# Reciprocals of a recurrence's denominators: from the VectorE instruction to a power of minus one on GpSimd

## The chip, the cores and the metric

One core of one Trainium2 chip. The metric is the device time of one launch in microseconds (us): 456.94 us before, the median of three runs (456.02 to 457.6). TensorE is called PE, VectorE DVE, ScalarE ACT, GpSimd POOL and SyncE SP, as in the profile.

## The reference, cut to what matters

The input is 16 sequences of 128 tokens of 256 channels. Two blocks follow each other, each with a residual:

```
# 1. a recurrence over time, per sequence and channel (keys k = layernorm(x), values v = ctx)
y_t = (e1 * aa + e2 * vt) / (e1 * bb + e2)       # numerator over denominator, for every token and channel
x = x + tanh(g_xattn) * y
# 2. a mixture of 32 experts of width 96, top 8, all experts computed and weighted
h = silu(x_norm @ w_gate.T) * (x_norm @ w_up.T) * routing_weight
x = x + tanh(g_ffn) * (h @ w_down.T)
```

The division in the first block needs one reciprocal for each token and channel: 16 x 128 x 256 of them, which is 16 tiles of 128 partitions x 256 elements.

## The kernel before

**Tiling.** The first block works on pairs of sequences: p = 0 to 7, 256 tokens each, in two halves kh of 128 channels. Channels lie on the partitions and time in the free dimension. The second block works on groups g = 0 to 3 of 512 tokens (two pairs) and on 24 slices j of 128 hidden units (4 of each expert), so 96 units n = 24 g + j. Weights, activations and hidden values are split into two float16 parts (high and low), so each product is three matmuls: `gate_up(n)` is 12 matmuls of 512 columns (L692) and `down(n)` is 6 (L704).

**The path of one pair.** ACT writes exp(k) into F (L264), DVE multiplies by the values (L437; POOL does it for p = 1, L368), a scan on DVE makes the decaying sums G for numerator and denominator together (L444), L449 adds the present token (`dve_sums`), L454 takes the reciprocal of the denominator in place (`dve_inverse`), L458 multiplies numerator, reciprocal and gate (`dve_mix`), and L463 adds the residual (`dve_residual`). PE then transposes (L650), statistics and norm follow on DVE, POOL (the inverse square root by a power, L356, on 128x2 elements), and ACT, and PE transposes back (L658). G is one buffer, used by every pair in turn.

**The path of one unit n.** PE `gate_up` into one of two PSUM buffers; ACT silu (L295); DVE times the up part (`dve_prod`, L512, one of its inputs in PSUM); DVE times the routing weight (`dve_h`, L519, both inputs in SBUF); ACT rounds to float16 (L302); POOL makes the rest (`pool_low`, L373, h_lo); PE `down`. `gate_up(n)` waits until `dve_prod(n-2)` has freed its PSUM buffer, `down(n)` waits for h_lo(n).

**Order.** Each engine has its own list written by hand, and each list is carried out in order. After a prologue that treats pairs 0 and 1, a loop over m = -5 to 95 issues on each engine: PE `gate_up(m+5)`, `down(m)`; ACT h_hi(m+1), silu(m+5); POOL h_lo(m+1); DVE `dve_h(m+2)` first and `dve_prod(m+5)` last. Pairs 2 to 7 are woven into this loop: `base(p)` is the loop index where a pair begins, and `pair_at(m, off)` says that slot m is `base(p) + off`. Scan, sums, inverse, mix of a pair stand in slots base+4 to base+8. The low halves of the weights (L360 on POOL for the first three slices, L506 on DVE for the others) are made in the prologue and in the first 24 units.

**In the prologue** POOL's list is: two inverse square roots, the values of pair 1 (L368), three weight slices (L360), an inverse square root for pair 0's second norm, and two more. DVE's is: scans of pair 0, both sums, both inverses, both mixes, residual, the scans of pair 1, statistics of pair 0, and so on.

Of the kernel before, what the change touches and what calls it, by code (L numbers as in the profile page):

```python
# [7 lines left out]
ALU = mybir.AluOpType  # L8
# [3 lines left out]
P = 128  # L12
# [48 lines left out]
def rwkv_moe_kernel(nc, x, xt, ctx, params, gate_wt, weights, out):  # L61
    with ExitStack() as st:
        def sb(name, shape, dt=F32):
            return st.enter_context(nc.sbuf_tensor(name, shape, dt))
# [4 lines left out]
        def sem(name):  # L69
            return st.enter_context(nc.semaphore(name))  # L70
# [29 lines left out]
        gate_lo = sb("gate_lo", [P, KH, NE], F16)  # L100
        ident = sb("ident", [P, P])
        halfpow = sb("halfpow", [P, PAIR])
        rate, keep = sb("rate", [P, KH]), sb("keep", [P, KH])
        u_used, u_low, c_in = sb("u_used", [P, KH]), sb("u_low", [P, KH]), sb("c_in", [P, KH])
        tg = sb("tg", [P, 2])
# [47 lines left out]
        hh_ready, hl_ready, down_done = sem("hh_ready"), sem("hl_ready"), sem("down_done")  # L153
        evac_ready, out_done = sem("evac_ready"), sem("out_done")
        dve_step = sem("dve_step")


        def base(p):
# [204 lines left out]
        def pool_values(pool, p):  # L363
            pool.wait_ge(ctx_loaded[p], 16)
            for kh in range(KH):
                pool.wait_ge(F_ready, KH * p + kh + 1)
                f = F[:, p % 2, kh]
                nc.gpsimd.tensor_tensor(f[:, PAIR:, 1:], f[:, 0:PAIR, 1:], by_batch(ctxT[:, kh, tokens(p)]),  # L368
                                        ALU.mult).then_inc(kv_ready, 1)

        def pool_low(pool, n):
            pool.wait_ge(hh_ready, n + 1)
            nc.gpsimd.tensor_tensor(h_lo[:, n % SRING, :], hidden[:, n % HRING, :], h_hi[:, n % SRING, :],  # L373
                                    ALU.subtract).then_inc(hl_ready, 1)

        @block.gpsimd
        def _(pool):
            nc.gpsimd.memset(halfpow[:], -0.5).then_inc(consts_set, 1)
            nc.gpsimd.memset(ident[:], 0.0).then_inc(consts_set, 1)
            pool.wait_ge(consts_set, 2)  # L380
            nc.gpsimd.affine_select(out=ident[:], in_=ident[:], compare_op=ALU.not_equal, fill=1.0, base=0,
                                    pattern=[[-1, P]], channel_multiplier=1).then_inc(ident_ready, 1)
            nc.gpsimd.memset(lam[:, :, :, 1:], 1.0)
            nc.gpsimd.memset(lam[:, :, :, 0:1], 0.0)
            nc.gpsimd.memset(F[:, 0, :, :, 0:1], 0.0)
            nc.gpsimd.memset(F[:, 1, :, :, 0:1], 0.0).then_inc(consts_set, 1)
            for p in range(2):
                pool_rsqrt(pool, ve1, rs1, p, var1_ready, rs1_ready)
            pool_values(pool, 1)
            for j in range(POOL_LOW):  # L390
                pool_weight_low(pool, j)
            pool_rsqrt(pool, ve2, rs2, 0, var2_ready, rs2_ready)
            pool_rsqrt(pool, ve1, rs1, 2, var1_ready, rs1_ready)
            pool_rsqrt(pool, ve2, rs2, 1, var2_ready, rs2_ready)
            for m in range(-LEAD, NU):
                if 0 <= m + 1 < NU:
                    pool_low(pool, m + 1)
                if (p := stats_at(m)) is not None:
                    pool_rsqrt(pool, ve1, rs1, p, var1_ready, rs1_ready)
                if (p := pair_at(m, 10)) is not None:  # L400
                    pool_rsqrt(pool, ve2, rs2, p, var2_ready, rs2_ready)
# [44 lines left out]

        def dve_sums(dve, ch, p, kh):
            now = G[:, kh, :, 0:T]
            ch.link(nc.vector.scalar_tensor_tensor(now, now, c_in[:, kh:kh + 1], F[:, p % 2, kh, :, 1:], ALU.mult,  # L449
                                                   ALU.add))  # L450

        def dve_inverse(dve, ch, kh):
            den = G[:, kh, 0:PAIR, 0:T]
            ch.link(nc.vector.reciprocal(den, den))  # L454

        def dve_mix(dve, ch, kh):
            num = G[:, kh, PAIR:, 0:T]
            ch.link(nc.vector.scalar_tensor_tensor(num, num, tg[:, 0:1], G[:, kh, 0:PAIR, 0:T], ALU.mult, ALU.mult))  # L458

# [68 lines left out]
        def _(dve):  # L528
# [26 lines left out]
            for kh in range(KH):  # L555
                dve_sums(dve, ch, 0, kh)
            for kh in range(KH):
                dve_inverse(dve, ch, kh)
            for kh in range(KH):
                dve_mix(dve, ch, kh)  # L560
            dve_residual(dve, 0)
            dve.wait_ge(kv_ready, KH)
            dve.wait_ge(x2_ready, 1)
# [3 lines left out]
            dve_sums(dve, ch, 1, 0)  # L567
            dve_sums(dve, ch, 1, 1)
            dve_shift2(dve, 0)
            dve_inverse(dve, ch, 0)  # L570
            dve_inverse(dve, ch, 1)
            dve_mix(dve, ch, 0)
            dve_mix(dve, ch, 1)
            dve_residual(dve, 1)
            dve_x_low(dve, 0)
            dve_stats1(dve, ch, 2)
# [7 lines left out]
            for m in range(-LEAD, NU):  # L584
# [24 lines left out]
                    dve_sums(dve, ch, p, 0)  # L609
                if (p := pair_at(m, 6)) is not None:  # L610
                    dve_sums(dve, ch, p, 1)
                    dve_inverse(dve, ch, 0)
                if (p := pair_at(m, 7)) is not None:
                    dve_inverse(dve, ch, 1)
                if (p := pair_at(m, 8)) is not None:
                    dve_mix(dve, ch, 0)
                    dve_mix(dve, ch, 1)
                    dve_residual(dve, p)
                if (p := pair_at(m, 10)) is not None:
                    dve_stats2(dve, ch, p)  # L620
# [156 lines left out]
```

## Time and profile before

| what | us |
|---|---|
| median of three runs | 456.94 |
| the profiled execution | 456.1 |
| its span, first to last instruction | 454.3 |
| busy: PE / DVE / ACT / POOL | 400.5 / 341.6 / 183.5 / 135.1 |

The profile names an instruction by its engine, its line (L454) and the tiles it writes and reads, with partitions x elements. A duration is from start to end as the profiler saw it, so that an instruction which is held up after its start looks longer. Idle time is put down to the event that ended it. "The chain that ended last" is followed back from the last instruction, at each step to what released it.

### The profile page before, as it was taken

The numbers are of one execution on the slowest core, as the hardware profiler recorded it, in microseconds if no ns is written. First come the engines' busy times: TensorE is split into PE (matmuls) and PEld (weight loads), VectorE is DVE, ScalarE is ACT, GpSimd is POOL, SyncE is SP. The second block draws the span as 40 slices with busy tenths as digits, with TensorE's granted clock in tenths as the row PEclk, the third lists the DMA queues.
The fourth block names the chain that finished last, engine by engine and source line by source line (L and its number), as shares of the span: only waits on it lengthen the run. The fifth ranks groups of instructions, "written<-read, shape, count | busy, mean of one in ns | idle before, by whom it ended". The sixth has DMA issues, their size and how long they took to land.

```text
span 454.3 us, 5221 instructions
## 1 busy us (share of the span) xinstructions
PE 400.5 (88%) x1936; PEld 187.1 (41%) x1936; DVE 341.6 (75%) x518; ACT 183.5 (40%) x309; POOL 135.1 (30%) x128
## 2 busy tenths in 40 slices
PE   1025979698699999999999999999999999999995
PEld 1012523343244444444444444444444444444442
DVE  5995789689797779889757879799657765555553
ACT  5314663374153653263233562533334222222221
POOL 3601032223133233333233332333322333333223
PEclk9999999899899999999999999999999999999999
DMA  7801452222330001000000001000000010000001
GB/s 258 265 1 35 131 173 78 71 69 69 121 124 2 0 1 47 0 2 0 1 0 1 0 1 48 1 1 0 1 0 1 0 48 1 0 2 0 1 0 46
DMA packets 11449, 18.19 MB, mean 40 GB/s; under 512 B 1184, under 2 KB 7328, under 8 KB 11424
## 3 DMA queue, kind: packets, MB, share of 16 engines
q1 hardware_dynamic: 11136, 17.83, 12.2%
q8 instruction: 15, 0.25, 0.2%
q14 instruction: 10, 0.08, 0.1%
q10 hardware_dynamic: 288, 0.04, 0.0%
HBM read 15.77 MB, written 2.10 MB: 39 GB/s over the span
## 4 chain that ended last, share of the span: by engine, by line
PE 75%; DVE 18%; ACT 3%; issue 2%; DMA 1%; POOL 0%; DVEq 0%; ACTq 0%
PE ps_gu L692 49%; PE ps_acc L704 23%; DVE G L454 3%; DVE G L444 3%; DVE G L449 2%; DVE hidden L519 2%; DVE w_lo L506 2%; DVE G L458 1%; DVE hidden L512 1%; PE ps_b L650 1%; DVE st L406 1%; DMA x_nat<-in_x 1%; PE ps_a L638 1%; DVE xT L463 1%; DVE F L437 1%
## 5 line engine op out<-in xcount | busy, mean ns | idle before, releaser
L373 POOL TENSOR_TENSOR h_lo<-hidden,h_hi 128x512 f16<-128x512 f32 x96 | 113.2, 1180 | 255.2 <-ACT h_hi L302 255.2
L692 PE MATMUL ps_gu<-xn_hi,w_hi 128*128 128x512 f16 x384 | 147.9, 385 | 5.7 <-DVE hidden L512 5.7
L692 PE MATMUL ps_gu<-xn_hi,w_lo 128*128 128x512 f16 x384 | 148.0, 385 | 0.0
L692 PE MATMUL ps_gu<-xn_lo,w_hi 128*128 128x512 f16 x384 | 148.0, 385 | 0.0
L295 ACT ACTIVATE hidden<-ps_gu 128x512 f32<-128x512 f32 x96 | 57.3, 597 | 212.9 <-PE ps_gu L692 212.8
L512 DVE TENSOR_TENSOR hidden<-hidden,ps_gu 128x512 f32<-128x512 f32 x96 | 65.9, 687 | 91.4 <-ACT hidden L295 90.6
L519 DVE TENSOR_TENSOR hidden<-hidden,comb 128x512 f32<-128x512 f32 x96 | 127.9, 1334 | 0.0
L704 PE MATMUL ps_acc<-h_hi,w_hi 128*128 128x512 f16 x192 | 73.0, 380 | 1.3 <-POOL h_lo L373 1.3
L704 PE MATMUL ps_acc<-h_lo,w_hi 128*128 128x512 f16 x192 | 73.0, 380 | 0.0
L704 PE MATMUL ps_acc<-h_hi,w_lo 128*128 128x512 f16 x192 | 72.8, 379 | 0.0
L302 ACT CAST h_hi<-hidden 128x512 f16<-128x512 f32 x96 | 58.6, 611 | 13.5 <-DVE hidden L519 13.5
L692 PEld LDWEIGHTS ps_gu<-xn_hi,w_hi 128*128 128x128 f16 x384 | 38.1, 99 | 51.2 <-issue 10.4
L692 PEld LDWEIGHTS ps_gu<-xn_hi,w_lo 128*128 128x128 f16 x384 | 38.0, 99 | 46.8 <-issue 2.5
L692 PEld LDWEIGHTS ps_gu<-xn_lo,w_hi 128*128 128x128 f16 x384 | 38.1, 99 | 43.4 <-issue 2.4
L704 PEld LDWEIGHTS ps_acc<-h_hi,w_hi 128*128 128x128 f16 x192 | 18.8, 98 | 24.9 <-POOL h_lo L373 2.1
L454 DVE RECIPROCAL G<-G 128x256 f32<-128x256 f32 x16 | 28.0, 1751 | 0.3
L704 PEld LDWEIGHTS ps_acc<-h_hi,w_lo 128*128 128x128 f16 x192 | 18.8, 98 | 22.8 <-issue 0.3
L704 PEld LDWEIGHTS ps_acc<-h_lo,w_hi 128*128 128x128 f16 x192 | 18.8, 98 | 22.6 <-issue 0.3
L356 POOL TENSOR_TENSOR rs<-ve,halfpow 128x2 f32<-128x2 f32 x16 | 11.5, 720 | 53.9 <-DVE ve L415 33.2
L650 PE MATMUL ps_b<-ident,xT 128*128 128x128 f32 x28 | 5.3, 322 | 21.5 <-DVE xT L463 21.4
L444 DVE TENSOR_TENSOR_SCAN G<-lam,F 128x516 f32<-128x516 f32 x16 | 22.8, 1425 | 0.4
L506 DVE SCALAR_TENSOR_TENSOR w_lo<-w_stage,w_hi 128x768 f16<-128x768 f32 x21 | 20.9, 996 | 0.0
(93 smaller groups left out, 233.5 us busy)
## 6 DMA issues: line engine op xcount, KB each, us to landing
w_stage<-in_weights SPq DMA_DIRECT2D x24, 384.0 KB, 3.1
x_nat<-in_x SPq DMA_DIRECT2D x8, 256.0 KB, 4.7
ctxT<-in_ctx SPq DMA_DIRECT2D x8, 256.0 KB, 5.2
xT<-in_xt SPq DMA_DIRECT2D x8, 256.0 KB, 5.4
out_y<-xT SPq DMA_DIRECT2D x8, 256.0 KB, 2.1
gate_w<-in_gate ACTq DMA_DIRECT2D x1, 32.0 KB, 2.8
par<-in_params ACTq DMA_DIRECT2D x1, 4.0 KB, 2.4
```

What stands on the lines that cost most here:

```text
L295: nc.scalar.activation(hidden[:, n % HRING, :], ps_gu[:, n % 2, 0, :], ACT.Silu, scale=GU_UNSCALE).then_inc(silu_ready, 1)
L302: nc.scalar.copy(h_hi[:, n % SRING, :], hidden[:, n % HRING, :]).then_inc(hh_ready, 1)
L356: nc.gpsimd.tensor_tensor(rs[:, p], ve[:, p], halfpow[:].unsqueeze(2), ALU.pow).then_inc(done, 1)
L373: nc.gpsimd.tensor_tensor(h_lo[:, n % SRING, :], hidden[:, n % HRING, :], h_hi[:, n % SRING, :], ALU.subtract).then_inc(hl_ready, 1)
L444: ch.link(nc.vector.tensor_tensor_scan(flat(G[:, kh]), flat(lam[:, kh]), flat(F[:, p % 2, kh]), 0.0, ALU.mult, ALU.add))
L454: ch.link(nc.vector.reciprocal(den, den))
L506: nc.vector.scalar_tensor_tensor(w_lo[:, j, :], w_stage[:, j % WRING, :], WSCALE, w_hi[:, j, :], ALU.mult, ALU.subtract).then_inc(wl_dve, 1)
L512: nc.vector.tensor_tensor(h, h, ps_gu[:, n % 2, 1, :], ALU.mult).then_inc(prod_ready, 1)
L519: nc.vector.tensor_tensor(h, h, comb[:, n // NJ % 2, :], ALU.mult).then_inc(h_ready, 1)
L650: last = nc.tensor.transpose(nat[:, i, kh * P:(kh + 1) * P], xT[:, kh, at:at + T], ident[:])
L692: last = nc.tensor.matmul(ps_gu[:, n % 2, gu, :], w[:, j, col], xx[:, kh, tok], start=(kh == 0 and i == 0), stop=(kh == KH - 1 and i == 2))
L704: last = nc.tensor.matmul(ps_acc[:, m, :], w[:, j, col], h[:, n % SRING, :], start=(j == 0 and i == 0), stop=(j == NJ - 1 and i == 2), ski ...
```

## The change

The reciprocal instruction on DVE (16 times) goes. In its place POOL computes den ** -1 with a TENSOR_TENSOR of the operation `pow`, its second input a constant of -1 broadcast over 128x256 (`minus1`, a new 128x1 tile). DVE's sums now signal POOL with a semaphore `den_ready` and no longer wait for their own end; the mixes wait for POOL's `inv_ready`. On POOL the two powers of pair 0 stand ahead of the three weight slices, those of pair 1 behind the inverse square root of pair 0's second norm. In the loop they stand behind h_lo of slots base+6 and base+7.

```diff
@@ -100,6 +100,7 @@
         gate_lo = sb("gate_lo", [P, KH, NE], F16)
         ident = sb("ident", [P, P])
         halfpow = sb("halfpow", [P, PAIR])
+        minus1 = sb("minus1", [P, 1])
         rate, keep = sb("rate", [P, KH]), sb("keep", [P, KH])
         u_used, u_low, c_in = sb("u_used", [P, KH]), sb("u_low", [P, KH]), sb("c_in", [P, KH])
         tg = sb("tg", [P, 2])
@@ -153,6 +154,7 @@
         hh_ready, hl_ready, down_done = sem("hh_ready"), sem("hl_ready"), sem("down_done")
         evac_ready, out_done = sem("evac_ready"), sem("out_done")
         dve_step = sem("dve_step")
+        den_ready, inv_ready = sem("den_ready"), sem("inv_ready")
 
 
         def base(p):
@@ -368,6 +370,12 @@
                 nc.gpsimd.tensor_tensor(f[:, PAIR:, 1:], f[:, 0:PAIR, 1:], by_batch(ctxT[:, kh, tokens(p)]),
                                         ALU.mult).then_inc(kv_ready, 1)
 
+        def pool_inverse(pool, p, kh):
+            pool.wait_ge(den_ready, KH * p + kh + 1)
+            den = G[:, kh, 0:PAIR, 0:T]
+            nc.gpsimd.tensor_tensor(den, den, minus1[:].unsqueeze(2).broadcast_to([P, PAIR, T]),
+                                    ALU.pow).then_inc(inv_ready, 1)
+
         def pool_low(pool, n):
             pool.wait_ge(hh_ready, n + 1)
             nc.gpsimd.tensor_tensor(h_lo[:, n % SRING, :], hidden[:, n % HRING, :], h_hi[:, n % SRING, :],
@@ -375,6 +383,7 @@
 
         @block.gpsimd
         def _(pool):
+            nc.gpsimd.memset(minus1[:], -1.0)
             nc.gpsimd.memset(halfpow[:], -0.5).then_inc(consts_set, 1)
             nc.gpsimd.memset(ident[:], 0.0).then_inc(consts_set, 1)
             pool.wait_ge(consts_set, 2)
@@ -387,14 +396,22 @@
             for p in range(2):
                 pool_rsqrt(pool, ve1, rs1, p, var1_ready, rs1_ready)
             pool_values(pool, 1)
+            for kh in range(KH):
+                pool_inverse(pool, 0, kh)
             for j in range(POOL_LOW):
                 pool_weight_low(pool, j)
             pool_rsqrt(pool, ve2, rs2, 0, var2_ready, rs2_ready)
+            for kh in range(KH):
+                pool_inverse(pool, 1, kh)
             pool_rsqrt(pool, ve1, rs1, 2, var1_ready, rs1_ready)
             pool_rsqrt(pool, ve2, rs2, 1, var2_ready, rs2_ready)
             for m in range(-LEAD, NU):
                 if 0 <= m + 1 < NU:
                     pool_low(pool, m + 1)
+                if (p := pair_at(m, 6)) is not None:
+                    pool_inverse(pool, p, 0)
+                if (p := pair_at(m, 7)) is not None:
+                    pool_inverse(pool, p, 1)
                 if (p := stats_at(m)) is not None:
                     pool_rsqrt(pool, ve1, rs1, p, var1_ready, rs1_ready)
                 if (p := pair_at(m, 10)) is not None:
@@ -446,14 +463,11 @@
 
         def dve_sums(dve, ch, p, kh):
             now = G[:, kh, :, 0:T]
-            ch.link(nc.vector.scalar_tensor_tensor(now, now, c_in[:, kh:kh + 1], F[:, p % 2, kh, :, 1:], ALU.mult,
-                                                   ALU.add))
-
-        def dve_inverse(dve, ch, kh):
-            den = G[:, kh, 0:PAIR, 0:T]
-            ch.link(nc.vector.reciprocal(den, den))
-
-        def dve_mix(dve, ch, kh):
+            nc.vector.scalar_tensor_tensor(now, now, c_in[:, kh:kh + 1], F[:, p % 2, kh, :, 1:], ALU.mult,
+                                           ALU.add).then_inc(den_ready, 1)
+
+        def dve_mix(dve, ch, p, kh):
+            dve.wait_ge(inv_ready, KH * p + kh + 1)
             num = G[:, kh, PAIR:, 0:T]
             ch.link(nc.vector.scalar_tensor_tensor(num, num, tg[:, 0:1], G[:, kh, 0:PAIR, 0:T], ALU.mult, ALU.mult))
 
@@ -555,9 +569,7 @@
             for kh in range(KH):
                 dve_sums(dve, ch, 0, kh)
             for kh in range(KH):
-                dve_inverse(dve, ch, kh)
-            for kh in range(KH):
-                dve_mix(dve, ch, kh)
+                dve_mix(dve, ch, 0, kh)
             dve_residual(dve, 0)
             dve.wait_ge(kv_ready, KH)
             dve.wait_ge(x2_ready, 1)
@@ -567,10 +579,8 @@
             dve_sums(dve, ch, 1, 0)
             dve_sums(dve, ch, 1, 1)
             dve_shift2(dve, 0)
-            dve_inverse(dve, ch, 0)
-            dve_inverse(dve, ch, 1)
-            dve_mix(dve, ch, 0)
-            dve_mix(dve, ch, 1)
+            dve_mix(dve, ch, 1, 0)
+            dve_mix(dve, ch, 1, 1)
             dve_residual(dve, 1)
             dve_x_low(dve, 0)
             dve_stats1(dve, ch, 2)
@@ -609,12 +619,9 @@
                     dve_sums(dve, ch, p, 0)
                 if (p := pair_at(m, 6)) is not None:
                     dve_sums(dve, ch, p, 1)
-                    dve_inverse(dve, ch, 0)
-                if (p := pair_at(m, 7)) is not None:
-                    dve_inverse(dve, ch, 1)
                 if (p := pair_at(m, 8)) is not None:
-                    dve_mix(dve, ch, 0)
-                    dve_mix(dve, ch, 1)
+                    dve_mix(dve, ch, p, 0)
+                    dve_mix(dve, ch, p, 1)
                     dve_residual(dve, p)
                 if (p := pair_at(m, 10)) is not None:
                     dve_stats2(dve, ch, p)
```

## Rows read from the trace of the kernel before

**Rows 1.** The page: busy time and share of the span, and the chain by engine.
```profile
PE 400.5 (88%) x1936; PEld 187.1 (41%) x1936; DVE 341.6 (75%) x518; ACT 183.5 (40%) x309; POOL 135.1 (30%) x128
...
PE 75%; DVE 18%; ACT 3%; issue 2%; DMA 1%; POOL 0%; DVEq 0%; ACTq 0%
```

**Rows 2.** Windows: stretch, length, busy us (x instructions) of PE PEld DVE ACT POOL, clock, DMA.
```profile
41.60:120.00 78.40, 64.54 (x288) 28.66 (x285) 67.34 (x103) 40.56 (x62) 17.37 (x15) 0.96 0.31 96
120.00:438.00 318.00, 317.83 (x1561) 148.80 (x1562) 235.00 (x345) 124.31 (x212) 97.34 (x87) 0.99 0.04 12
```

**Rows 3.** Groups of instructions: busy us, mean ns | idle before.
```profile
L454 DVE RECIPROCAL G<-G 128x256 f32<-128x256 f32 x16 | 28.0, 1751 | 0.3
...
L378 POOL MEMSET halfpow<- 128x2 f32 x1 | 0.1, 100 | 0.3 <-POOLq L769 0.3
```

**Rows 4.** Single lines on POOL: min/median/max ns, first and last start in us.
```profile
L356 POOL TENSOR_TENSOR rs<-ve,halfpow x16: 690/690/1124, 5.1 to 323.4; 128x2 f32<-128x2 f32 x16
L368 POOL TENSOR_TENSOR F<-F,ctxT x2: 861/1064/1267, 10.5 to 11.7; 128x256 f32<-128x256 f32 x2
L360 POOL TENSOR_TENSOR w_lo<-w_stage,w_hi x3: 2079/2079/2559, 12.5 to 17.1; 128x768 f16<-128x768 f32 x3
L373 POOL TENSOR_TENSOR h_lo<-hidden,h_hi x96: 1151/1157/2030, 58.4 to 447.3; 128x512 f16<-128x512 f32 x96
```

**Rows 5.** Single lines on DVE: min/median/max ns, first and last start in us.
```profile
L454 DVE RECIPROCAL G<-G x16: 1742/1754/1757, 17.7 to 309.7; 128x256 f32<-128x256 f32 x16
L449 DVE SCALAR_TENSOR_TENSOR G<-G,c_in,F x16: 739/752/2008, 13.7 to 305.6; 128x512 f32<-128x512 f32 x16
L519 DVE TENSOR_TENSOR hidden<-hidden,comb x96: 677/1648/1658, 53.7 to 444.6; 128x512 f32<-128x512 f32 x96
L512 DVE TENSOR_TENSOR hidden<-hidden,ps_gu x96: 672/687/690, 47.1 to 441.8; 128x512 f32<-128x512 f32 x96
```

**Rows 6.** Timeline, one collision: start us, us, engine line, operation.
```profile
102.38 1.22 DVE L444 TENSOR_TENSOR_SCAN G<-lam,F 128x516 f32<-128x516 f32 x1
102.53 2.03 POOL L373 TENSOR_TENSOR h_lo<-hidden,h_hi 128x512 f16<-128x512 f32 x1 [3.87 <-ACT h_hi L302]
103.64 1.46 DVE L449 SCALAR_TENSOR_TENSOR G<-G,c_in,F 128x512 f32<-128x512 f32 x1
```

**Rows 7.** Timeline of the prologue, pairs 0 and 1.
```profile
12.52 6.64 POOL L360 TENSOR_TENSOR w_lo<-w_stage,w_hi 128x768 f16<-128x768 f32 x3
13.68 3.99 DVE L449 SCALAR_TENSOR_TENSOR G<-G,c_in,F 128x512 f32<-128x512 f32 x2
17.70 3.54 DVE L454 RECIPROCAL G<-G 128x256 f32<-128x256 f32 x2
21.28 1.00 DVE L458 SCALAR_TENSOR_TENSOR G<-G,tg 128x256 f32<-128x256 f32 x2
22.32 0.69 DVE L463 TENSOR_TENSOR xT<-G,xT 128x512 f32<-128x512 f32 x1
23.11 2.50 DVE L444 TENSOR_TENSOR_SCAN G<-lam,F 128x516 f32<-128x516 f32 x2
...
28.45 3.54 DVE L454 RECIPROCAL G<-G 128x256 f32<-128x256 f32 x2
```

**Rows 8.** The chain that ended last, two pieces of the steady loop: start, us, what.
```profile
130.03 2.59 PE ps_gu L692 x12
132.62 1.29 PE ps_acc L704 x6
```

**Rows 9.** Timeline in the steady loop, around the inverses of pair 4.
```profile
210.19 0.61 ACT L302 CAST h_hi<-hidden 128x512 f16<-128x512 f32 x1
...
210.88 1.16 POOL L373 TENSOR_TENSOR h_lo<-hidden,h_hi 128x512 f16<-128x512 f32 x1 [2.89 <-ACT h_hi L302]
...
214.76 1.16 POOL L373 TENSOR_TENSOR h_lo<-hidden,h_hi 128x512 f16<-128x512 f32 x1 [2.73 <-ACT h_hi L302]
...
217.26 0.38 PE L704 MATMUL ps_acc<-h_hi,w_hi 128*128 128x512 f16 x1
```

## The prediction

> **What bounds the kernel now.** I read the page first: PE is busy for 88% of the span, DVE for 75%, POOL for 30%, and the chain that ended last is PE for 75% and DVE for 18% [rows 1]. Averages hide two regimes, so the windows come next. From 120 to 438 us PE is busy for 317.83 of 318 us: there PE is the bound, and a shorter DVE gives nothing. From 41.6 to 120 us PE is busy for only 64.54 of 78.4 us, DVE for 67.34 [rows 2]; in that stretch (pairs 2 and 3, and the low weights) and in the prologue before 41.6 us DVE sets the pace. The grouped lines give the thing to be moved: 16 reciprocals of 1751 ns, 28.0 us [rows 3]. Eight of them (pairs 0 to 3) stand where DVE is the bound, eight (pairs 4 to 7) where PE is. So the most the removal can give is 8 x 1.75 = 14 us, and only if nothing comes in its place. Then I looked at what POOL asks for a power, and at what DVE does while POOL runs.
>
> **What one power of 128x256 costs.** No row shows one. The nearest is the kernel's own power, on 2 elements a partition: 690 ns in all but disturbed cases [rows 4]. A POOL instruction of nearly no work takes 100 ns (memset of 128x2) [rows 3]. That leaves 590 ns for two elements. How much of it repeats for each element is the whole question, and the new tile has 128 times as many elements.
>
> The lower bound: 690 ns is all set-up, and each further element costs no more than in a product or a difference. From 128x256 (861 ns at best) to 128x768 (2079 ns) [rows 4] that is 1218 / 512 = 2.38 ns an element, so 0.69 + 254 x 0.00238 = 1.29 us. The upper bound: all 690 ns repeat for each two, 128 x 0.69 = 88.3 us. Between: with 100 ns of start and 295 ns for each element, 0.1 + 256 x 0.295 = 75.6 us.
>
> I take 75.6 us. [...] It is nearer to the row than any other reading, though far from certain. I call the power's time D.
>
> **While POOL runs, DVE stops.** The difference h_lo at 102.53 takes 2.03 us instead of 1.16: it started inside a scan that ends at 103.60 and was held until then; the sum that follows at 103.64 took 1.46 instead of 0.75, held by the same h_lo [rows 6]. L519, with both inputs in SBUF, takes 677 ns alone and 1648 in the median, since it usually starts beside h_lo; L512, with one input in PSUM, never exceeds 690; the reciprocal, with one input, never exceeds 1757 [rows 5]. So a DVE operation with two SBUF inputs waits for POOL's running instruction to end, whole. Scan, sums, mix, residual, L519 and L506 are all of this kind. By this a power isn't hidden beside DVE, while the reciprocal itself let POOL pass. The Trainium skill, "SBUF — State Buffer", on the shared port pair, has the same rule: a DVE instruction with two SBUF inputs contends with a GpSimd instruction that reads SBUF, and the one that comes second blocks fully. By that rule the trace agrees; bandwidth sharing instead would stretch both a little and let h(m+3) run inside the long power, which would save one L519 at each.
>
> **Pair 0 (prologue).** Before: sums at 13.68 took 3.99 us for two, as POOL's weight slices (6.64 us from 12.52) ran against them, then 3.54 us of reciprocals, mixes 1.00, residual 0.69, next scan at 23.11 [rows 7]. After: the slices now stand behind the powers, so the sums take 2 x 0.75 [rows 5] and end at 15.2. The powers end at 15.2 + 2D. Then the three slices (3 x 2.08 = 6.24 [rows 4]) meet the mixes and the residual (1.00 + 0.69), all with two SBUF inputs, and alternate with them, 7.9 us together: the scan starts at 23.1 + 2D. What the slices' move saves at the sums and the reciprocals' 3.5 us are used up by the slices' new place: pair 0 costs +2D.
>
> **Pair 1.** The powers follow the sums, the reciprocals go (3.54 us at 28.45, the same form as for pair 0): 2D - 3.5. During them DVE has only a 0.16 us shift to do; the inverse roots queued on POOL behind them (pair 2's first norm, pair 1's second) wait for DVE results that come later anyway.
>
> **Pairs 2 and 3.** DVE is the bound. A power starts when the sum is done and h_lo of that slot is out. Beside it DVE can do only L512 (0.69); next in its list stands L519, which is blocked. Each pair: 2 x (D - 0.69) - 3.5 = 2D - 4.9. Two pairs: 4D - 9.8.
>
> **Pairs 4 to 7.** PE is the bound and has work in hand; one `gate_up` is 2.59 us, one `down` 1.29, a unit 3.89 with its gap [rows 8]. The h_lo that ended at 210.88 + 1.16 = 212.04 is used at 217.26, 5.2 us later, and the next starts at 214.76, so POOL has 2.7 us idle in a slot [rows 9]. The first power of a pair starts as DVE has done L512 of unit base+10. PE still holds down(base+5), then gate_up and down in turn to down(base+7): 1.3 + 2 x 3.9 = 9.1 us. Gate_up(base+13) needs L512 of base+11, which in DVE's list stands behind the blocked L519 and the second sum: about 3.0 us after the power's end. Stall: D + 3.0 - 9.1, D - 6. The second power starts at that time, PE then has one unit (3.9), and the next gate_up waits for L519 and L512, 1.4 us behind the power: D - 2.5. Together 2D - 8.5 for a pair (nothing, if D is under 2.5), 8D - 34 for four. I allow 3 us a pair either way, 12 us in all.
>
> **The sum.** 2D + (2D - 3.5) + (4D - 9.8) + (8D - 34) = 16D - 47.3. The new semaphores come with about 0.05 us each and are left out. The profiled execution took 456.1 us (span 454.3), 0.84 us under the median of 456.94, a difference that counts for nothing here. With D = 75.6: 456.1 + 1209.6 - 47.3 = 1618 us.
>
> **Rivals.** First, *the power overlaps its own elements*: the 590 ns are the length of one block or of one pass through a filled pipeline, so that further elements are cheaper. With blocks of four, D = 0.1 + 64 x 0.59 = 37.9 us and the time is 456.1 + 606 - 47 = 1015 us; with blocks of sixteen, D = 9.5 and the time 561 us. For it: multiplication on POOL plainly runs at 2.38 ns an element. Against: no row shows a power with more than two elements. This covers D from 5 to 60 us, times of 490 to 1370 us.
>
> Second, *the power is nearly all set-up*, which ends on the other side. It is one mechanism: D = 1.29 us, under the reciprocal's 1.75. Pair 0 costs 2D = +2.6, pair 1 2.6 - 3.5 = -0.9, pairs 2 and 3 2.6 - 4.9 = -2.3 each, pairs 4 to 7 nothing: -2.9 us, 453.2 us, faster by 0.6%. It decides from 8D = 13.3, D below 1.66 us; against it stands that a product takes 861 ns for this tile and the power of two elements already 690, and that a power so cheap would have to run at the speed of a product. The Trainium skill, "GPSIMD Engine Reference", on elementwise performance, gives about 2.6 cycles an element for two-input work, which would put a 128x256 instruction at an estimated 0.55 us over its start and the kernel in this case; it speaks of add, and the row of the power shows 295 ns an element where that rule has 2.2.
>
> Third, *small but over the break-even*, D from 1.7 to 5 us: the prologue and pairs 2 and 3 grow by 8D - 13.3, pairs 4 to 7 begin to stall above 2.5 us; D = 3 gives +10.7 and about +2, 469 us. Its lower edge, up to D = 1.9, is no change.
>
> **How the numbers follow.** 75.6 us a power (or up to 88.3): 0.44. Overlapping elements, 490 to 1370 us: 0.32. Small but over: 0.10, of which 0.04 within 0.3%. Nearly all set-up: 0.14, of which 0.11 faster by over 0.3% and 0.03 within (the port's collisions in pairs 2 and 3 can eat its 2.9 us). A measurement of this kernel tells 0.3% from no change, 1.4 us. That makes faster 0.11, same 0.07, slower 0.82. The upper bound of D gives 456.1 + 1413 - 47 = 1822 us, with 12 us of allowance 1834; a little of that tail can be left out. The lower end has to take in the small powers, down to the fast case at 453. So the range runs from 453 to 1750 us, wide because one cost is unknown by a factor of 60.
>
> **What would show it.** Each step has its row in the profile after: the power's mean for 128x256 on POOL (75.6 us, against 1.3 or 10 to 40); POOL the engine with most busy time (135 + 1210 of 1616); PE's share down to about a quarter; the chain mostly POOL; one L519 in each slot of a power stretched to nearly D; the sums of pair 0 at 0.75 us each with the slices behind the powers; PE waiting on L512 or on h_lo twice for each pair. A power under 2 us would make the prediction wrong in size and perhaps in sign. If D is long but DVE's two-input instructions aren't stretched, the blocking step is wrong, at a price of some us a pair.

## The result, and the profile after

The changed kernel takes 1074.93 us (median of four runs, 1074.42 to 1076.73) against 456.48 for the kernel before; the ratio is 2.354, 95% interval 2.350 to 2.359. Slower, as forecast, but by 618 us where 1162 were forecast. The profiled execution took 1076.7 us, its span 1074.9, against 456.1 and 454.3: 620.6 us to explain.

The page of the changed kernel: busy time, span in 40 slices (PE's share, granted clock), chain by engine, and the costliest groups. It answers [rows 1] and [rows 3].

```profile
PE 420.7 (39%) x1936; PEld 192.1 (18%) x1936; DVE 323.8 (30%) x502; ACT 183.0 (17%) x309; POOL 794.2 (74%) x145
...
PE   0000000660037012993107310798012801299998
...
PEclk9999999985559555997558755799555955599999
...
POOL 63%; PE 26%; DVE 7%; ACT 2%; issue 1%; DMA 0%; DVEq 0%; ACTq 0%
...
L376 POOL TENSOR_TENSOR G<-G,minus 128x256 f32<-128x256 f32 x16 | 660.2, 41268 | 5.8 <-DVE G L466 5.8
...
L472 DVE SCALAR_TENSOR_TENSOR G<-G,tg 128x256 f32<-128x256 f32 x16 | 19.9, 1242 | 614.3 <-POOL G L376 614.3
```

One power of 128x256 takes 41.27 us, where the reciprocal took 1.75 [rows 3]. POOL, idle for 70% before, now holds 63% of the chain. DVE waits 614.3 us at the mixes, which need the powers' results. PE is nearly empty in most slices. From the first powers in the loop on, its granted clock (PEclk, in tenths of full speed) is at half in the slices in which it stands; in the prologue the row shows it full although PE stands there too.

The timeline of the changed kernel around the powers of pair 2 (start, duration, instruction) shows what runs beside one:

```profile
226.15 41.12 POOL L376 TENSOR_TENSOR G<-G,minus 128x256 f32<-128x256 f32 x1 [1.95 <-DVE G L466]
...
226.59 0.72 DVE L533 TENSOR_TENSOR hidden<-hidden,comb 128x512 f32<-128x512 f32 x1
...
229.36 0.68 DVE L533 TENSOR_TENSOR hidden<-hidden,comb 128x512 f32<-128x512 f32 x1
...
267.25 1.15 POOL L381 TENSOR_TENSOR h_lo<-hidden,h_hi 128x512 f16<-128x512 f32 x1
267.31 1.36 DVE L472 SCALAR_TENSOR_TENSOR G<-G,tg 128x256 f32<-128x256 f32 x1 [34.30 <-POOL G L376]
268.35 41.30 POOL L376 TENSOR_TENSOR G<-G,minus 128x256 f32<-128x256 f32 x1
268.45 0.61 PE L711 MATMUL ps_acc<-h_hi,w_hi 128*128 128x512 f16 x1 [34.39 <-POOL h_lo L381]
...
312.67 1.11 PE L657 MATMUL ps_b<-ident,xT 128*128 128x128 f32 x4 [41.47 <-DVE xT L477]
```

L533 is L519 of before, with both inputs in SBUF. I had it blocked for the length of the power; it takes 0.72 us just after a power's start and 0.68 us 3 us into it. DVE goes on until 233.0, when it reaches the mix in slot base+8, and stands there through the rest of the first power (34.3 us) and all of the second. PE stands 34.39 us for an h_lo that is queued behind the first power on POOL, then 41.47 us for the residual behind the second.

Pair 4 shows the same first stop, again ended by h_lo:

```profile
526.23 0.61 PE L711 MATMUL ps_acc<-h_hi,w_hi 128*128 128x512 f16 x1 [33.64 <-POOL h_lo L381]
```

The times at which PE starts the transposes of each pair's residual (L650 before, L657 after) give the loss of each pair. Before, for pairs 0 to 3:

```profile
23.07 1.12 PE L650 MATMUL ps_b<-ident,xT 128*128 128x128 f32 x4 [13.26 <-DVE xT L463]
33.81 1.12 PE L650 MATMUL ps_acc<-ident,xT 128*128 128x128 f32 x4 [3.05 <-DVE xT L463]
83.20 1.12 PE L650 MATMUL ps_b<-ident,xT 128*128 128x128 f32 x4 [3.73 <-DVE xT L463]
119.95 0.63 PE L650 MATMUL ps_b<-ident,xT 128*128 128x128 f32 x4 [4.38 <-DVE xT L463]
```

After, pairs 0, 1 and 3 (pair 2 stands in the timeline above):

```profile
101.27 1.12 PE L657 MATMUL ps_b<-ident,xT 128*128 128x128 f32 x4 [91.33 <-DVE xT L477]
191.12 1.12 PE L657 MATMUL ps_acc<-ident,xT 128*128 128x128 f32 x4 [80.73 <-DVE xT L477]
...
423.01 1.09 PE L657 MATMUL ps_b<-ident,xT 128*128 128x128 f32 x4 [42.12 <-DVE xT L477]
```

The delays are 78.2, 157.3, 229.5 and 303.1 us, and 620.6 at the end. With D = 41.27 put into the terms of the prediction:

| stretch | my term | at D = 41.27 | measured | measured as |
|---|---|---|---|---|
| pair 0 | 2D | 82.5 | 78.2 | 2D - 4.3 |
| pair 1 | 2D - 3.5 | 79.0 | 79.1 | 2D - 3.4 |
| pair 2 | 2D - 4.9 | 77.6 | 72.2 | 2D - 10.3 |
| pair 3 | 2D - 4.9 | 77.6 | 73.6 | 2D - 8.9 |
| pairs 4 to 7 and the end | 8D - 34 | 296.2 | 317.5 | 8D - 12.7 |
| sum | 16D - 47.3 | 613.0 | 620.6 | 16D - 39.7 |

So the structure, sixteen powers in full on the way to the end, holds within 8 us of 621. Part of that closeness is luck, since 13.7 us too much for pairs 0, 2 and 3 stand against 21.3 too little for the rest. The size D does not hold: 41.27 for 75.6.

### The profile page after: what moved, and what is told of

It reads as the page before. It is cut to its first block, busy times and chain, and to the rows that moved or that the text cites. A ratio compares the mean times of both kernels' runs of the same rounds, so it can differ in the third digit from the quotient of the medians.

```text
span 1074.9 us, 5211 instructions
## 1 busy us (share of the span) xinstructions
PE 420.7 (39%) x1936; PEld 192.1 (18%) x1936; DVE 323.8 (30%) x502; ACT 183.0 (17%) x309; POOL 794.2 (74%) x145
## 4 chain that ended last, share of the span: by engine, by line
POOL 63%; PE 26%; DVE 7%; ACT 2%; issue 1%; DMA 0%; DVEq 0%; ACTq 0%
POOL G L376 61%; PE ps_gu L699 17%; PE ps_acc L711 7%; DVE G L461 2%; POOL h_lo L381 1%; DVE xT L477 1%; DVE hidden L533 1%; DVE G L472 1%; PE ps_b L657 1%; DVE G L466 1%; DVE F L454 0%; ACT L297 0%; ACT hidden L297 0%; ACT h_hi L304 0%; DVE st L423 0%
## 5 line engine op out<-in xcount | busy, mean ns | idle before, releaser
L376 POOL TENSOR_TENSOR G<-G,minus 128x256 f32<-128x256 f32 x16 | 660.2, 41268 | 5.8 <-DVE G L466 5.8
L472 DVE SCALAR_TENSOR_TENSOR G<-G,tg 128x256 f32<-128x256 f32 x16 | 19.9, 1242 | 614.3 <-POOL G L376 614.3
L711 PE MATMUL ps_acc<-h_hi,w_hi 128*128 128x512 f16 x192 | 75.9, 395 | 204.4 <-POOL h_lo L381 204.4
L699 PE MATMUL ps_gu<-xn_hi,w_hi 128*128 128x512 f16 x384 | 152.2, 396 | 3.2 <-DVE hidden L526 3.2
L699 PE MATMUL ps_gu<-xn_lo,w_hi 128*128 128x512 f16 x384 | 152.2, 396 | 0.0
L699 PE MATMUL ps_gu<-xn_hi,w_lo 128*128 128x512 f16 x384 | 151.5, 394 | 0.0
L657 PE MATMUL ps_b<-ident,xT 128*128 128x128 f32 x28 | 7.7, 431 | 342.1 <-DVE xT L477 342.1
L533 DVE TENSOR_TENSOR hidden<-hidden,comb 128x512 f32<-128x512 f32 x96 | 123.5, 1288 | 0.0
L526 DVE TENSOR_TENSOR hidden<-hidden,ps_gu 128x512 f32<-128x512 f32 x96 | 65.8, 685 | 116.2 <-ACT hidden L297 116.0
L711 PE MATMUL ps_acc<-h_lo,w_hi 128*128 128x512 f16 x192 | 75.9, 395 | 0.0
L711 PE MATMUL ps_acc<-h_hi,w_lo 128*128 128x512 f16 x192 | 75.9, 395 | 0.0
L657 PEld LDWEIGHTS ps_b<-ident,xT 128*128 128x128 f32 x28 | 5.0, 216 | 347.8 <-DVE xT L477 347.8
L699 PEld LDWEIGHTS ps_gu<-xn_hi,w_hi 128*128 128x128 f16 x384 | 38.9, 101 | 49.8 <-issue 10.3
L699 PEld LDWEIGHTS ps_gu<-xn_lo,w_hi 128*128 128x128 f16 x384 | 38.8, 101 | 45.8 <-issue 5.7
L657 PE MATMUL ps_acc<-ident,xT 128*128 128x128 f32 x4 | 1.1, 435 | 80.7 <-DVE xT L477 80.7
```

The lines of the kernel that those rows point to most:

```text
L376: nc.gpsimd.tensor_tensor(den, den, minus1[:].unsqueeze(2).broadcast_to([P, PAIR, T]), ALU.pow).then_inc(inv_ready, 1)
L526: nc.vector.tensor_tensor(h, h, ps_gu[:, n % 2, 1, :], ALU.mult).then_inc(prod_ready, 1)
L533: nc.vector.tensor_tensor(h, h, comb[:, n // NJ % 2, :], ALU.mult).then_inc(h_ready, 1)
L657: last = nc.tensor.transpose(nat[:, i, kh * P:(kh + 1) * P], xT[:, kh, at:at + T], ident[:])
L699: last = nc.tensor.matmul(ps_gu[:, n % 2, gu, :], w[:, j, col], xx[:, kh, tok], start=(kh == 0 and i == 0), stop=(kh == KH - 1 and i == 2))
L711: last = nc.tensor.matmul(ps_acc[:, m, :], w[:, j, col], h[:, n % SRING, :], start=(j == 0 and i == 0), stop=(j == NJ - 1 and i == 2), ski ...
```

## The experiments

**e1: what a power costs by size.** Appended to the kernel before, behind all other work (in short form):

```
+ for n in (1, 2, 4, 8, 16, 32, 64, 128, 256): out[:, 0:n] = pow(in[:, 0:n], -1)      # on POOL, waited for one by one
+ on 64 elements: pow(in, -0.5); pow(in, full tile of -1); pow(1.0, -1); in * -1
```

> The kernel before, with a row of POOL instructions appended after all other work, alone on the chip: powers of 1, 2, 4, ... 256 elements a partition, then four instructions on 64 elements (exponent -0.5; exponent -1 read from a full tile instead of a broadcast one; base 1.0 instead of 1.7; a product). Theory A (set-up plus a constant price for each element): two rows fix the line, 690 ns at 2 and about 41.1 us at 256, so 159 ns an element on 371 ns: 530 ns at 1, 1.0 us at 4, 1.6 at 8, 2.9 at 16, 5.5 at 32, 10.6 at 64, 20.7 at 128, and 10.6 us for each power on 64. Theory B (blocks): 1 and 2 cost the same, 690 ns, and the time rises in steps of 0.64 us every 4 elements. Theory C (the price depends on the operands): the exponent of -0.5 is cheaper than -1, or the base of 1.0 is, or the broadcast operand is what makes the new power dear. The product: about 0.25 us by all three.

The groups by line and form of that run (busy us, mean ns | idle before):

```profile
L417 POOL TENSOR_TENSOR probe_out<-probe_in,minus 128x256 f32<-128x256 f32 x1 | 41.1, 41115 | 0.1
...
L422 POOL TENSOR_TENSOR probe_out<-probe_in,probe_exp 128x64 f32<-128x64 f32 x1 | 10.5, 10542 | 0.1
L417 POOL TENSOR_TENSOR probe_out<-probe_in,minus 128x64 f32<-128x64 f32 x1 | 10.5, 10518 | 0.1
L422 POOL TENSOR_TENSOR probe_out<-probe_in,halfpow 128x64 f32<-128x64 f32 x1 | 10.5, 10517 | 0.1
L422 POOL TENSOR_TENSOR probe_out<-probe_one,minus 128x64 f32<-128x64 f32 x1 | 10.5, 10515 | 0.1
...
L417 POOL TENSOR_TENSOR probe_out<-probe_in,minus 128x4 f32<-128x4 f32 x1 | 1.0, 1006 | 0.1
L417 POOL TENSOR_TENSOR probe_out<-probe_in,minus 128x2 f32<-128x2 f32 x1 | 0.7, 709 | 0.1
L417 POOL TENSOR_TENSOR probe_out<-probe_in,minus 128x1 f32<-128x1 f32 x1 | 0.5, 548 | 0.1
...
L422 POOL TENSOR_TENSOR probe_out<-probe_in,minus 128x64 f32<-128x64 f32 x1 | 0.3, 292 | 0.1
```

Theory A, closely: (41115 - 548) / 255 = 159 ns an element on some 390 ns of start. No steps (1, 2 and 4 elements differ), and neither exponent, base nor the broadcast operand matters. A product of the same 64 elements takes 292 ns, 36 times less. Of the 690 ns of the row that I had [rows 4], 320 repeat and 370 are start; I had taken 590 as repeating.

The Trainium skill, "GPSIMD Engine Reference", section 3.1, has two-input work at about 2.6 cycles an element. For the product the traces are not far from it: from 292 ns for 64 elements to 606 ns for 256 (the shortest in e2) it is 1.6 ns an element, 2.0 cycles of the page's 1.2 GHz. A power's 159 ns are 191 of them, so the figure can't be carried over to a power.

**e2: the same instructions with a cheap operation.** The denominators are not inverted here.

```diff
-                                    ALU.pow).then_inc(inv_ready, 1)
+                                    ALU.mult).then_inc(inv_ready, 1)
```

> The changed kernel with a product by the constant -1 in place of the power, so that the denominators aren't inverted: the same instructions, waits and order, with the cheapest operation POOL has on two inputs (861 ns at best on this tile). Theory A (all of the loss is the power's own duration): the 619 us vanish, and by my sum, 8D - 13.3 with D near 0.75, the kernel comes out some 7 us faster than before, 449 us. Rival (the hand-over costs by itself: waits, the slices' new place in the prologue, DVE blocked by POOL's reads): 455 to 460 us even with a cheap operation.

444.57 us, ratio 0.975 (0.971 to 0.979): 11.8 us faster than before, more than theory A's 7. So the hand-over, its semaphores and the new place of the weight slices together cost less than they free; all of the loss comes with the power's duration, for nothing else differs. The transposes of pairs 0 to 3 start 2.7, 4.4, 7.7 and 12.7 us earlier than before, and the gain then stays. The first two lines below, of its timeline, answer [rows 7]: the sums take 1.42 us in place of 3.99, and DVE is free of 3.54 us of reciprocals.

```profile
13.80 1.42 DVE L466 SCALAR_TENSOR_TENSOR G<-G,c_in,F 128x512 f32<-128x512 f32 x2
...
14.63 1.62 POOL L376 TENSOR_TENSOR G<-G,minus 128x256 f32<-128x256 f32 x2 [1.95 <-DVE G L466]
...
15.72 2.58 DVE L472 SCALAR_TENSOR_TENSOR G<-G,tg 128x256 f32<-128x256 f32 x2 [0.50 <-POOL G L376]
16.21 5.64 POOL L362 TENSOR_TENSOR w_lo<-w_stage,w_hi 128x768 f16<-128x768 f32 x3
...
20.45 3.75 DVE L461 TENSOR_TENSOR_SCAN G<-lam,F 128x516 f32<-128x516 f32 x2
```

My term for pair 0 charged all three slices ahead of the next scan. The last lines show why that is too much: the scans start while the slices still run, and take 1.25 us more for it, after mixes and residual took their part of the wait.

**e3 and e4: prologue alone, loop alone.** In e3 only pairs 0 and 1 take POOL's power, in e4 only pairs 2 to 7; the others keep the reciprocal on DVE.

```diff
e3, POOL's loop:
-                if (p := pair_at(m, 6)) is not None:
-                    pool_inverse(pool, p, 0)
-                if (p := pair_at(m, 7)) is not None:
-                    pool_inverse(pool, p, 1)
e4, POOL's prologue:
-            for kh in range(KH):
-                pool_inverse(pool, 0, kh)
...
-            for kh in range(KH):
-                pool_inverse(pool, 1, kh)
```

> Only pairs 0 and 1 take their reciprocals on POOL; in the loop DVE makes them as before. Theory A (the losses of prologue and loop add up; the prologue's is four powers less what they replace): the trace of the changed kernel has the second transposes 157.3 us late, so 456.5 + 157 = 614 us; my sum has 4D - 3.5 = 161.6, 618 us. PE's busy time stays near 400.5 us, as it does not stop again once it runs. Rival (part of the prologue's delay is won back later, as weights and transfers are further ahead when PE starts): under 605 us.

> Only pairs 2 to 7 take their reciprocals on POOL. Theory A (additive): 620.6 - 157.3 = 463.3 us over the kernel before, 920 us; my sum had 12D - 43.8 = 451.4, 908 us. PE's busy time is up by some 20 us against before, as in the changed kernel, since it restarts at the lower clock after each power. Rival (the loop's cost hangs on the state that the prologue leaves, such as weights that are already there): 900 us or less, or over 930.

e3: 613.54 us, 157 over the kernel before, as read from the trace (theory A; my sum said 161.6). e4: 916.41 us, 460 over before, against the 463 read and the 451 of my sum. Together 617, the whole of 618: the two losses add up and nothing is won back. PE's busy time, of e3 first, then of e4, is in the first lines of the two pages:

```profile
PE 400.6 (65%) x1936; PEld 187.4 (31%) x1936; DVE 336.5 (55%) x514; ACT 183.5 (30%) x309; POOL 298.9 (49%) x133
```

```profile
PE 417.6 (46%) x1936; PEld 191.6 (21%) x1936; DVE 327.6 (36%) x506; ACT 183.0 (20%) x309; POOL 630.7 (69%) x141
```

The same 1936 matmuls cost 400.6 us where PE once started is not stopped, and 417.6 where it is stopped twelve times. The chain of the changed kernel shows it behind pair 4 (start, us, what):

```profile
570.44 1.12 PE ps_b L657 x4
571.56 4.08 PE ps_gu L699 x12
```

The windows of that stretch (their columns are those of [rows 2], the clock third from the end) have the granted clock:

```profile
572.00:574.00 2.00, 2.00 (x6) 0.70 (x5) 0.00 (x0) 0.00 (x0) 0.00 (x0) 0.50 0.00 0
...
576.00:578.00 2.00, 2.00 (x13) 1.16 (x12) 1.69 (x2) 1.98 (x3) 1.14 (x1) 1.00 0.03 8
```

The first `gate_up` after this stop takes 4.08 us in place of 2.59 (4.08 to 5.09 over the six pairs), and single matmuls 0.61 to 0.64 in place of 0.38: PE restarts at 1.2 GHz, the lower of its two levels, and is back at 2.4 after 4 to 6 us. That is 20.2 us in the changed kernel (420.7 less 400.5), 3.4 for each of the six pairs in the loop; in e4 it is 17.1 us, 2.9 a pair.

**e5: what a power keeps from DVE.** Three phases behind the kernel before, in which DVE runs a stream of products with both inputs in SBUF (in short form):

```
+ phase 1: POOL pow 128x256, then DVE 70 products 128x512
+ phase 2: DVE 70 products, POOL pow 128x256 into the running stream
+ phase 3: POOL 8 subtractions 128x512 beside 16 products
```

> The kernel before, with three phases appended after all other work. Phase 1: POOL computes one power of 128x256, and 1.8 us after its start DVE begins 70 products of 128x512 with both inputs in SBUF. Phase 2: the same stream of 70 runs already when POOL's power starts. Phase 3: eight subtractions of 128x512 on POOL beside 16 of those products. Theory A (my prediction's: whoever comes second waits for the whole instruction): the first product of phase 1 takes some 39 us, and the power of phase 2 waits for one product, then holds up the next by 41 us. Theory B (the power has its inputs read early, or in moments that fall between, and holds nothing while it computes): all 140 products take 0.68 us, the power of phase 1 41.1 us, the one of phase 2 under 1 us more. Theory C (the power takes each element when it gets to it, and waits for the port each time): products 0.68 us, but the powers stretch well beyond 41.1 us, by up to 0.68 us for every few elements. Phase 3 is the control: by all three the products and subtractions wait for each other, products of up to 1.65 us and subtractions of up to 2.0 us.

DVE's product line in the stretch of each phase (min/median/max ns, first and last start; a product on the edge of a stretch counts in both), then POOL's two powers and the subtractions:

```profile
L654 DVE TENSOR_TENSOR hidden<-hidden,comb x71: 679/693/693, 454.4 to 505.3; 128x512 f32<-128x512 f32 x71
...
L654 DVE TENSOR_TENSOR hidden<-hidden,comb x71: 679/693/985, 505.3 to 556.4; 128x512 f32<-128x512 f32 x71
...
L654 DVE TENSOR_TENSOR hidden<-hidden,comb x16: 680/1108/1525, 556.4 to 574.0; 128x512 f32<-128x512 f32 x16
...
L410 POOL TENSOR_TENSOR probe_out<-probe_in,minus 128x256 f32<-128x256 f32 x1 | 41.1, 41127 | 0.1
L416 POOL TENSOR_TENSOR probe_out<-probe_in,minus 128x256 f32<-128x256 f32 x1 | 41.3, 41280 | 0.0
L421 POOL TENSOR_TENSOR h_lo<-hidden,h_hi 128x512 f16<-128x512 f32 x8 | 11.9, 1486 | 9.5 <-DVE thr L655 8.9
```

Theory B. Beside a running power no product is held (693 ns at most), and the stream does not stretch the power (41.13 us). Where the power starts into the stream (506.36), the product that starts 0.33 us later takes 985 ns, 0.3 us longer, and the power 0.15; the next 55 take 692 or 693. The control behaves as in [rows 6]: subtractions 1.49 us in the mean in place of 1.16, products up to 1.5. A power touches what DVE needs only for some 0.3 us at its start. That its 256 inputs are fetched then, and computed from elsewhere, would fit; the runs don't show it.

The Trainium skill, "SBUF — State Buffer", "Who interferes with whom", says that the first comer of such a pair gets the port for the whole instruction and the other fully blocks. For subtractions beside scans and products this case's traces agree (h_lo 2.03 us for 1.16 [rows 6], L519 1.65 for 0.68 [rows 5]); for the power they don't (products of 693 ns during 41 us), and the measurement decides.

**e6, e10, e11: shorter powers.** The changed kernel with the power on a part of each tile; the remaining denominators are not inverted.

```diff
-            den = G[:, kh, 0:PAIR, 0:T]
-            nc.gpsimd.tensor_tensor(den, den, minus1[:].unsqueeze(2).broadcast_to([P, PAIR, T]),
+            den = G[:, kh, 0:PAIR, 0:T // 4]          # T // 8 in e10, T // 16 in e11
+            nc.gpsimd.tensor_tensor(den, den, minus1[:].unsqueeze(2).broadcast_to([P, PAIR, T // 4]),
```

> The changed kernel with the power on only the first 32 of the 128 time steps (128x64 in place of 128x256; the other denominators are not inverted), so D = 10.5 us instead of 41.3 and all else alike. Theory A (each power counts in full down to a few us, 16D and a constant): 1075 - 16 x 30.8 = 582 us. Theory B (a straight line between the product, D = 0.8 at 444.6 us, and the power, 41.3 at 1075, so that no part of a power is hidden at either end): 444.6 + 9.7 x 15.57 = 596 us. Theory C (PE's stalls of a few us do not let its clock fall, so that the restart cost of some 20 us in PE's busy time vanishes too): 565 us or less, PE busy near 400 us.

> The changed kernel with the power on 16 of the 128 time steps only (128x32, so D = 5.4 us; the other denominators are not inverted). Theory A (each of the 16 powers counts in full, back from 585.6 us at D = 10.5 with 16 us for each us of D): 504 us. Theory B (below about 8 us the powers of pairs 4 to 7 are largely hidden in PE's slack of 5 us, only the eight of pairs 0 to 3 count, from the product's 444.6 us at D = 0.8): 481 us. The truth may lie between if the second power of a pair shows and the first does not.

> As the last, with the power on 8 of the 128 time steps (128x16, D = 2.9 us). Theory A (16 count): 464 us. Theory B (8 count): 444.6 + 8 x 2.1 = 461 us. Either way the break-even with the reciprocal on DVE, 456 us, lies at D of 2.3 to 2.4 us, not at the 1.66 us of my sum, for the hand-over itself proved cheaper than I had it.

| D, us (mean of 16) | 0.8 (e2) | 3.0 (e11) | 5.6 (e10) | 10.7 (e6) | 41.27 (changed) |
|---|---|---|---|---|---|
| median, us | 444.57 | 450.63 | 507.66 | 585.63 | 1074.93 |
| us for each us of D since the last | | 2.7 | 22 | 15.5 | 16.0 |

From 10.7 us upwards theory A of e6 holds, 16 powers in full: with the D measured it gives 585.3 us. Its clock theory (C) fails, as PE's busy time there is still 413.6 us. Below, theory B of e10 fails (481 for 507.66; A had 504), and of e11 both do: D = 3.0 costs less than either, 450.63 us, 1.3% faster than before (ratio 0.983 to 0.991). In e11 DVE waits for POOL at four mixes in all, those of the prologue, and the transposes of pairs 2 to 7 follow each other as closely as in e2; at most the 4 powers of the prologue count, some 3 us for each us of D. In e10 it waits at ten:

```profile
DVE G L472 <- POOL G L376: 10.4, 4, 2.8
```

```profile
DVE G L472 <- POOL G L376: 51.1, 10, 5.4
```

(Both from the waits, e11 first: us in total, times, longest.) So there is an edge between 3.0 and 5.6 us. A reading that fits, and that no run between the two tests: up to about a slot, 3.9 us [rows 8], both powers of a pair are ready at the mixes in base+8; a longer one keeps DVE at a mix, with the next L533 and L526 (L512 of before) behind it. In e10 pairs 4 to 7 then cost some 8 us each at once (from the spacing of their transposes: 36.4 and 76.6 us between successive pairs, against 28.8 and 68.4). The break-even with the reciprocal on DVE lies above 3.0 us and below 5.6, not at the 1.66 of my sum, nor at the 2.4 that I gave with e11.

**e7 to e9: is there a version that beats both?** e2 says where the gain would be: in the sums of pair 0 and on DVE before 120 us. e7 takes the first alone, with the reciprocals on DVE; e8 also moves those of pairs 0 and 1 to ACT, as exp(-ln(den)); e9 those of pairs 2 and 3 too.

```diff
e7, POOL's prologue:
+            pool.wait_ge(den_ready, KH)
             for j in range(POOL_LOW):
                 pool_weight_low(pool, j)
e8, e9, in the place of pool_inverse (e8: pairs 0 and 1, e9: 0 to 3):
+                nc.scalar.activation(den, den, ACT.Ln).then_inc(ln_ready, 1)
...
+                nc.scalar.activation(den, den, ACT.Exp, scale=-1.0).then_inc(inv_ready, 1)
```

> The kernel before, reciprocals on DVE, with one thing of the change: POOL holds its three weight slices back until both sums of pair 0 are done. Theory A (the slices ran against the sums: 3.99 us for two that take 1.4 in the changed kernel; the reciprocal has one input and lets POOL pass, so 3.5 us of the slices' 5.5 are hidden beside the reciprocals now): 2.5 us off the sums, about 1 us back at the mixes, so 1 to 2 us faster, 455 us. Rival (what is saved at the sums is paid again at mixes and residual): 456 to 457 us.

> Reciprocals off DVE, but not onto POOL: for pairs 0 and 1 ACT computes exp(-ln(den)), four activations of about 0.42 us a pair and a table load of 1.28; pairs 2 to 7 stay on DVE, and the slices wait for the sums as in e7. The product on POOL brought pair 1's transposes 4.4 us forward. Theory A (latency decides in the prologue: 3.0 us instead of 3.5 a pair): 1 to 3 us faster than before, 454 us. Rival (the load and ACT's weight work in front of it come on top): no change or slower, 457 us or more.

> As the last, with pairs 2 and 3 on ACT too, in slot base+7 ahead of silu. Theory A (DVE is the bound in this stretch, so 3.5 us of work taken off it for each pair come back in full; the product on POOL gained 8.3 us here): 5 to 8 us faster than the last, 447 to 449 us. Rival (ACT's 1.7 us of work and two table loads of 1.28 us stand in front of silu, so L512, and with it PE, wait): no gain or a loss against the last, 454 us or more.

e7 gives 454.78 us, ratio 0.9961 (0.9945 to 0.9977). Its timeline shows both halves of the theory: the sums in 1.42 us, and the slices beside reciprocals which keep their 3.54 us, with about 1.1 us paid back at the mixes (2.09 for 1.00):

```profile
13.46 1.42 DVE L559 SCALAR_TENSOR_TENSOR G<-G,c_in,F 128x512 f32<-128x512 f32 x2
...
14.91 3.54 DVE L456 RECIPROCAL G<-G 128x256 f32<-128x256 f32 x2
14.96 4.82 POOL L361 TENSOR_TENSOR w_lo<-w_stage,w_hi 128x768 f16<-128x768 f32 x3 [2.62 <-DVE G L559]
18.49 2.09 DVE L460 SCALAR_TENSOR_TENSOR G<-G,tg 128x256 f32<-128x256 f32 x2
```

e8 gives 454.47 us, ratio 0.9945 (0.9925 to 0.9965); from e7 the intervals don't tell it apart. e9 gives 455.64, ratio 0.9975 (0.9959 to 0.9991): the theory that DVE's relief comes back in full (447 to 449 us) fails, and its rival holds. The reason is on ACT (timeline of e9, pair 2):

```profile
69.68 1.28 ACT L275 ACT_TABLE_LOAD   x1
70.97 0.72 ACT L275 ACTIVATE G<-G 128x256 f32<-128x256 f32 x2
71.72 1.28 ACT L279 ACT_TABLE_LOAD   x1
73.01 0.72 ACT L279 ACTIVATE G<-G 128x256 f32<-128x256 f32 x2
73.75 1.28 ACT L309 ACT_TABLE_LOAD   x1
...
75.68 0.69 DVE L545 TENSOR_TENSOR hidden<-hidden,ps_gu 128x512 f32<-128x512 f32 x1 [2.91 <-ACT hidden L309]
```

Three table loads, 3.84 us, and 1.4 us of work stand in front of the silu (L309), and DVE stands 2.91 us before it can multiply its result (L545). I had counted on two loads. Over the run DVE waits 96.8 us for silu in e9 and 90.8 in e8. The best version is then e8 or e7, 0.4 to 0.6% under the kernel before, and e7 is one wait.

## Why the prediction came out as it did

The direction and the engine were right. The range of 453 to 1750 us held the time, but one so wide would have held it for any D from 1.3 to 83 us. The figure was wrong: 1618 us for 1075. By its own steps:

- **What bounds the kernel.** Right, and e2 confirms it from the other side: freeing DVE is worth something until 120 us and nothing after (12.7 us gained by pair 3, none later).
- **The power's price, 75.6 us: wrong, and the cause of the whole miss.** It is 41.27. The step took 100 ns (a memset's time) as the start of a power and let the other 590 ns repeat. e1 shows 390 ns of start and 159 for an element. With 41.27 in the same sum the forecast is 456.1 + 660.3 - 47.3 = 1069 us, 7.6 under the profiled execution. One row with two elements can't part start from slope; I used a start from another operation, and the 295 ns that the prediction calls shown by the row were this reading of it. The rival of overlapping elements came nearest, 1015 us with D = 37.9, but its mechanism (blocks of four) isn't what happens: there are no steps.
- **DVE blocked while POOL runs: wrong for the power.** It was right for the differences beside which the rows showed it [rows 6], and e5 shows it again for subtractions, yet a power holds DVE up by 0.3 us at most. It cost the sum little, for DVE stands all the same, one slot later, at the mix that needs the power's result. That pair 2 came out 10.3 us under 2D would fit 3.5 for the reciprocals and the 6.9 us that DVE works on beside the first power (226.15 to 233.0).
- **Pair 0: 2D for 2D - 4.3.** The first mix runs beside the second power (at 56.25). Behind that power only one mix, 1.78 us, and the residual, 2.01, are left: 4.0 us from the powers' end (97.3) to the scan (101.32), where I had 7.9. The first power also starts after the first sum (14.65), not after both.
- **Pair 1: right**, 79.0 for 79.1.
- **Pairs 2 and 3: 5.4 and 4.0 us too dear each.** DVE goes on for nearly 7 us beside the first power, where I gave it one L512 beside each, and does nothing more until the mixes.
- **Pairs 4 to 7: 21 us too cheap.** The two stalls of PE were 35.3 and 38.8 us by my terms, 74.0 together; pair 4 shows 33.64 and 41.47, 75.1. The sum is near; the split and the waits aren't. I had both stalls end with L512; the first ends with the h_lo queued behind the power on POOL, the second with the residual, and the second power overlaps with nothing but one `down`. What I left out is PE's restart at the lower clock, about 3.4 us a pair, 14 us of the 21. The stalls, 4.8 us longer over the four pairs than my terms, take another part, and some 3 us stay open.
- **The break-even at 1.66 us: wrong.** It is between 3.0 and 5.6 us, as the hand-over itself gains 11.8 us at D = 0.8 where my terms gave 6.9, and the powers of pairs 2 to 7 cost nothing up to at least 3.0 us. The third rival had 469 us for D = 3; e11 measured 450.63.

## What to carry to other kernels

An operation's duration on a tiny tile says nothing about a large one until a second size parts start from slope; measure two sizes before moving work of 128 times the size, and keep the two ends of the range apart until then. A function moved to an idle engine is worth what the engine's price for that function leaves, and here that was 24 times the price of the dedicated instruction. Where an idle engine's own work is handed on in order, work put in front of it costs nothing while its result is ready when due (here up to at least 3.0 us) and shows almost in full beyond some edge (here below 5.6 us). In a stretch where TensorE is the bound, a stop that lets its clock fall is paid a second time at the restart.

## What the runs showed of the hardware

- A power on GpSimd takes about 0.39 us and 159 ns for each element of a partition, whatever the exponent (-1, -0.5), the base (1.0, 1.7) or the form of the second operand; a product of 64 elements takes 292 ns, a power 10.5 us.
- A running power and a stream of VectorE products with both inputs in SBUF don't slow each other (693 ns at most, 41.13 us), but for one product held by 0.3 us at the power's start, while beside GpSimd's subtractions of 1.16 us such a product takes up to 1.66 us in place of 0.68 [rows 5].
- In the loop, after stops of 33 to 42 us, and still after those of 5.4 us (pair 4 in e10) and 10.9 us (pair 4 in e6), TensorE's first matmuls of 512 columns take 0.61 to 0.64 us in place of 0.38; its busy time is 410.4 and 413.6 us in e10 and e6, against 400.5 before. The stops in the prologue alone (91 and 81 us in e3) leave it at 400.6.
- exp(-ln(x)) written as two activations brings a table load of 1.28 us ahead of each of the two, and in the loop a third ahead of the silu behind them (e9).
